# Two expert ramps reordered: stage loads ahead of rows, statistics and routing moved, warm-up matmuls added

### Which function is being tuned?

```python
x = x + jnp.tanh(g_xattn[0]) * _L0_xattn_ref(_layernorm(x, axis=-1), ctx_1024, ctx_1024, ...)
x = x + jnp.tanh(g_ffn[0]) * _L0_ffn_ref(_layernorm(x, axis=-1), L0_ffn_centroids, ...)
x = x + jnp.tanh(g_xattn[1]) * _L1_xattn_ref(_layernorm(x, axis=-1), ctx_1024, ctx_1024, ...)
x = x + jnp.tanh(g_ffn[1]) * _L1_ffn_ref(_layernorm(x, axis=-1), L1_ffn_wg_red, L1_ffn_wg, ...)
...
assign = jnp.argmax(aff, axis=1)                      # layer 0: ReLU experts, hidden width 512
h = jax.nn.relu(jnp.einsum('etd,efd->etf', xn, w1) + b1[:, None, :])
y = x[None, :, :] + jnp.einsum('etf,edf->etd', h, w2) + b2[:, None, :]
...
indices_s = jnp.argmax(gates, axis=1)                 # layer 1: GELU experts, hidden width 512
h = jax.nn.gelu(x @ w1[e] + b1[e], approximate=False)
out = out + mask * (h @ w2[e] + b2[e])
```

### What does the change do?

- SyncE reads the first eight expert numbers at once and issues all eight stage loads, then reads the first 13 block numbers and issues the 13 row loads; before, three stage loads went first and five were issued between the rows.
- Layer 0's statistics of groups 6 and 7 are made in two steps of their own. Its last two early scatters are issued in the last attention step, ahead of that step's power operation, and more late scatters go ahead of the last power operation in both layers.
- The early table is no longer a block of its own on VectorE: its operations stand between the four residual operations of the same step.
- On VectorE the routing of the last batch moves: in layer 1 ahead of the expert loop, in layer 0 behind the second transposed tile; ranks on TensorE move from turn -1 to turn 0.
- TensorE runs extra matmuls of 512 columns, whose result nobody reads, ahead of each expert loop: two in layer 0 and four in layer 1.

```diff
@@ -47,9 +47,9 @@
     NB = len(BATCHES)
     BMAX = GT
     EARLY = 4
-    STATS = (((3, 4), (5,), (6, 7)), ((2, 3, 4), (5, 6), (7,)))
-    NS, NR, NO = 8, 16, 8
-    SCATTERS = (((3, 0),) * 6, ((0, 2), (2, 1), (3, 1), (3, 1), (3, 1), (3, 0)))
+    STATS = (((3, 4), (5,), (), (6,), (7,)), ((2, 3, 4), (5, 6), (7,)))
+    NS, NR, NO, NF = 8, 16, 8, 8
+    SCATTERS = (((3, 0),) * 5 + ((5, 0),), ((0, 2), (2, 1), (3, 1), (3, 1), (3, 1), (3, 0)))
     CHUNK = 13
     LATER = ST - CHUNK
     assert D == P and S * 2 == P and GT * TILES == P and ST % CHUNK == 0 and BATCHES[EARLY][1] - (E - 1) == CHUNK
@@ -252,17 +252,17 @@
                 def wait_table(s):
                     sp.wait_ge(s_eid, 2 * l + (1 if s < CHUNK else 2))
 
-                def load_stage(s):
+                def load_stage(s, known=None):
                     wait_table(s)
-                    expert = load_table(sp, eid, s, 1, E - 1)[0]
+                    expert = load_table(sp, eid, s, 1, E - 1)[0] if known is None else known[s]
                     if l == 1 or s >= NS:
                         sp.wait_ge(s_yb, l * ST + s - NS + 1)
                     sp.dma_start(stage[s % NS][:, :], t[f"EX_{l}"][bass.ds(expert * P, P), :]
                                  ).then_inc(s_stage[s % NS], 16)
 
-                def load_rows(s):
+                def load_rows(s, known=None):
                     wait_table(s)
-                    block = load_table(sp, blk, s, 1, DUMMY)[0]
+                    block = load_table(sp, blk, s, 1, DUMMY)[0] if known is None else known[s]
                     if s == 0:
                         for i in range(4):
                             sp.wait_ge(s_sc[i], 16 * (l + 1) * BATCHES[EARLY][1] // 4)
@@ -280,12 +280,15 @@
                     end = load_table(sp, tot_i, e, 1, E * REGION * P - P)[0]
                     sp.dma_start(sorted_rows[l][bass.ds(end, P), :], pad_rows[:, :]).then_inc(s_fill, 16)
 
-                for s in range(3):
-                    load_stage(s)
+                wait_table(0)
+                experts = load_table(sp, eid, 0, NS, E - 1)
+                for s in range(NF):
+                    load_stage(s, experts)
+                blocks = load_table(sp, blk, 0, CHUNK, DUMMY)
                 for s in range(CHUNK):
-                    load_rows(s)
-                    if s + 3 < NS:
-                        load_stage(s + 3)
+                    load_rows(s, blocks)
+                    if s % 2 and NF + s // 2 < NS:
+                        load_stage(NF + s // 2, experts)
                 sp.wait_ge(s_toti, l + 1)
                 for e in range(E):
                     fill_pad(e)
@@ -402,9 +405,10 @@
 
             def tail(l, gone):
                 early = BATCHES[EARLY][1]
-                scatter_rows(l, gone, max(early, (NB - 3) * GT))
+                middle = max(early, (NB - (1, 2)[l]) * GT)
+                scatter_rows(l, gone, middle)
                 pow_b(l, NB - 1)
-                scatter_rows(l, max(early, (NB - 3) * GT), TILES)
+                scatter_rows(l, middle, TILES)
 
             def scatter_out(l, s):
                 pool.wait_ge(s_out, l * ST + s + 1)
@@ -527,7 +531,7 @@
                     if (l, i) == (0, 0):
                         act.activation(half_g[:, :], tanh_g[:, 2:3], ACT.Copy, scale=0.5)
                     b = batch_after(i - 1)
-                    if b is not None:
+                    if b is not None and (l, b) != (0, NB - 2):
                         columns(l, b)
 
             def next_gate():
@@ -565,6 +569,8 @@
                             act.wait_ge(s_add, s - 1)
                         act.activation(x2b[s % 2][:, :], r[:, 0:D], ACT.Identity, bias=r[:, C3:C3 + 1],
                                        scale=r[:, C2:C2 + 1]).then_inc(s_x2, 1)
+                    if (l, s) == (0, 0):
+                        columns(0, NB - 2)
                     if (l, s) == (0, 3):
                         columns(0, NB - 1)
 
@@ -778,38 +784,53 @@
                 link(dve.reciprocal(grec[:, sl], gsum[:, sl]))
                 dve.tensor_scalar(ROW[:, sl, C4], grec[:, sl], tanh_g[:, 3:4], None, ALU.mult).then_inc(s_cols, 1)
 
-            def residual(l, i):
+            def residual(l, i, table):
 
                 part = tiles_of(i)
                 dve.wait_ge(s_PV, n(l, i))
                 pO4 = pO[:, :, 0:2 * VW].rearrange("p b (j c) -> p b j c", j=2)
                 two = rden[:, part].rearrange("p (b j) -> p b j", b=2)
-                link(dve.reciprocal(two, pO4[:, :, :, VW - 1]))
+                recip = mark(dve.reciprocal(two, pO4[:, :, :, VW - 1]))
                 if (l, i) == (0, 0):
                     dve.wait_ge(s_xz, 1)
-                for j in range(GT):
+                te = [1, CHUNK, E]
+
+                def row(j):
                     tt = i * GT + j
-                    ins = dve.scalar_tensor_tensor(ROW[:, tt, 0:D + E], pO4[:, j // 2, j % 2, 0:D + E], rden[:, tt:tt + 1],
-                                                   X[:, tt, 0:D + E], ALU.mult, ALU.add)
-                ins.then_inc(s_x1, 1)
-
-            def early_table(l):
...
+                    return dve.scalar_tensor_tensor(ROW[:, tt, 0:D + E], pO4[:, j // 2, j % 2, 0:D + E], rden[:, tt:tt + 1],
+                                                    X[:, tt, 0:D + E], ALU.mult, ALU.add)
+                if table:
+                    dve.wait_ge(s_full, l + 1)
+                    made = mark(dve.tensor_scalar(full_i[:, :], fcnt_i[:, :], 7, None, ALU.logical_shift_right))
+                after(recip)
+                row(0)
+                if table:
+                    after(made)
+                    made = mark(dve.tensor_copy(full[:, :], full_i[:, :]))
+                row(1)
...
+                row(3).then_inc(s_x1, 1)
+                if table:
+                    after(made)
+                    after(ends)
+                    made = mark(dve.tensor_tensor(fjump[:, :, :], fpast[:, :, :], fskip[:, :].unsqueeze(1).to_broadcast(te),
+                                                  ALU.mult))
+                    ends = mark(dve.reduce_sum(eid_f[:, 0:CHUNK], fpast[:, :, :], X_AXIS))
+                    after(made)
+                    made = mark(dve.reduce_sum(blk_f[:, 0:CHUNK], fjump[:, :, :], X_AXIS))
+                    after(ends)
+                    dve.tensor_scalar(eid[:, 0:CHUNK], eid_f[:, 0:CHUNK], float(E - 1), None, ALU.min)
+                    dve.tensor_scalar(taken_end[:, 1:E + 1], fend[:, :], float(CHUNK), None, ALU.min).then_inc(s_taken, 1)
+                    after(made)
+                    dve.tensor_tensor(blk[:, 0:CHUNK], blk_f[:, 0:CHUNK], iota_s[0:1, 0:CHUNK], ALU.add).then_inc(s_eid, 1)
 
             def early_taken(l):
 
@@ -849,8 +870,8 @@
                 stats_a(0, 0)
                 gate_columns()
                 shift_a(0, 0)
+                value_bias()
                 stats_a(0, 1)
-                value_bias()
                 shift_a(0, 1)
                 prep_query(1)
                 gate_norm()
@@ -887,20 +908,20 @@
                         evict_v(0, i + 1)
                     if b is not None:
                         route_slot(l, b)
-                        if b == EARLY + 1:
-                            early_table(l)
                         if b == EARLY + 2:
                             early_taken(l)
+                    if l == 0 and 0 < i < G - 2:
+                        shift_a(0, i + 2)
                     for g in stats_in_step(l, i):
                         if (l, g) != (0, 3):
                             stats_a(l, g)
-                    if i + 2 < G and (l, i) != (0, 0):
-                        shift_a(l, i + 2)
+                    if l == 1 and i + 2 < G:
+                        shift_a(1, i + 2)
                     if (l, i) == (0, 1):
                         gate_scale()
-                    if b is not None:
+                    if b is not None and (l, b) != (0, NB - 2):
                         route_columns(l, b)
-                    residual(l, i)
+                    residual(l, i, b == EARLY + 1)
 
             def make_hat(l, s):
                 at = l * ST + s
@@ -954,6 +975,8 @@
                     after(part_of_out[s])
                     dve.bn_aggr(ob[s % NO][:, XM:XM + 2], bnO[s % 2][:, :]).then_inc(s_out, 1)
 
+                if l == 1:
+                    route_pick(1, NB - 1, NB - 2)
                 for i in range(-4, ST + 1):
                     if i + 4 < ST:
                         make_hat(l, i + 4)
@@ -963,15 +986,16 @@
                         out_stats(i - 2)
                     if 0 <= i - 1:
                         make_out(i - 1)
-                    if i == -3:
-                        route_pick(l, NB - 1, NB - 2 if l == 1 else None)
-                    if i == -1:
+                    if i == -2 and l == 0:
+                        route_columns(0, NB - 2)
+                        route_pick(0, NB - 1)
```

(33 more changed lines are left out.)

### What does the profiler show before the change?

How to read it: one execution, slowest core, us unless ns; L and a number is a source line. 1 busy time by engine, 2 the same in 40 slices (tenths; PEclk the granted TensorE clock), 3 DMA queues, 4 the chain that set the end, 5 groups by cost and what they waited for, 6 DMA issues and landing times.

```text
span 308.7 us, 8451 instructions
## 1 busy us (share of the span) xinstructions
PE 265.2 (86%) x2192; PEld 234.3 (76%) x2192; DVE 216.1 (70%) x1074; ACT 188.6 (61%) x602; POOL 181.3 (59%) x208
## 2 busy tenths in 40 slices
PE   7898699834999999999988897884499999999990
PEld 7666477523989999999975655553399999999990
DVE  3899878954497889888775697788648465665550
ACT  2777679640677879788807887762075656666640
POOL 6255888751777745555635358885177757455553
PEclk9999989995699999999999999997569999999997
DMA  7996110146778998998129001115767798998700
GB/s 200 342 408 274 35 45 31 50 157 173 197 207 243 284 266 245 273 257 240 37 53 245 0 17 44 50 49 167 209 174 212 227 288 244 277 262 257 228 24 0
DMA packets 39966, 53.97 MB, mean 175 GB/s; under 512 B 5707, under 2 KB 26321, under 8 KB 39664
## 3 DMA queue, kind: packets, MB, share of 16 engines
q1 hardware_dynamic: 35088, 43.94, 49.4%
q0 software_dynamic: 4544, 9.09, 8.2%
q10 hardware_dynamic: 288, 0.40, 0.5%
HBM read 43.00 MB, written 11.36 MB: 176 GB/s over the span
## 4 chain that ended last, share of the span: by engine, by line
PE 55%; DVE 13%; POOL 11%; issue 10%; DMA 3%; ACT 3%; POOLq 1%; SPq 1%; DVEq 0%; ACTq 0%
PE bank L1212 22%; PE pO L1223 21%; POOL sorted_rows L379 8%; PE bank L1200 3%; PE bank L1039 2%; DVE ROW L792 2%; POOL ROW L368 2%; DMA sorted_rows<-ROW,slot 2%; DMA rows<-sorted_rows 2%; DVE bnB L684 2%; PE pO L1150 2%; PE pO L1039 1%; ACT xn L480 1%; POOL rA L327 1%; PE pO L1095 1%
## 5 line engine op out<-in xcount | busy, mean ns | idle before, releaser
L558 ACT ACTIVATE hT<-bank,stage 128x128 f32<-128x128 f32 x312 | 88.3, 366 | 29.3 <-PE bank L1212 27.8
L1212 PE MATMUL bank<-rT,stage 128*128 128x128 f32 x624 | 88.8, 288 | 0.0
L1223 PE MATMUL pO<-W,hT 128*128 x624 | 83.1, 278 | 0.0
L1212 PEld LDWEIGHTS bank<-rT,stage 128*128 128x128 f32 x624 | 80.7, 202 | 0.8 <-DVE rT L927 0.4
L1223 PEld LDWEIGHTS pO<-W,hT 128*128 128x128 f32 x624 | 76.9, 195 | 0.3 <-issue 0.3
L379 POOL DMA_INDIRECT sorted_rows<-ROW,slot x64 | 63.3, 989 | 20.5 <-issue 19.9
L413 POOL DMA_INDIRECT out_dram<-ob,rows x39 | 37.9, 972 | 27.0 <-DVE ob L946 18.3
L413 POOL DMA_INDIRECT x_rows<-ob,rows x39 | 37.9, 971 | 26.5 <-DVE ob L955 17.4
L911 DVE TENSOR_SCALAR hat<-rows 128x128 f32<-128x128 f32 x78 | 27.6, 354 | 25.4 <-DMA rows<-sorted_rows 24.2
L368 POOL TENSOR_TENSOR ROW<-pinB,minus_half 128x8 f32<-128x8 f32 (+1 forms) x16 | 21.8, 1360 | 30.4 <-DVE pinB L730 30.3
L1200 PE MATMUL bank<-ident,hat 128*128 128x128 f32 x78 | 23.0, 295 | 13.4 <-DVE hat L911 13.0
(11 more groups left out here) (180 smaller groups left out, 421.1 us busy)
## 6 DMA issues: line engine op xcount, KB each, us to landing
stage<-in_EX_dram SPq DMA_DIRECT2D x78, 323.0 KB
rows<-sorted_rows SPq DMA_DIRECT2D x78, 72.0 KB, 3.2
W<-in_W_dram SPq DMA_DIRECT2D x2, 2048.0 KB, 13.6
X<-x_rows SPq DMA_DIRECT2D x8, 276.0 KB, 5.1
X<-in_x_dram SPq DMA_DIRECT2D x8, 256.0 KB, 6.4
ctxT<-in_ctxT_dram SPq DMA_DIRECT2D x8, 256.0 KB, 6.6
sorted_rows<-pad_rows SPq DMA_DIRECT2D x18, 72.0 KB
sorted_rows<-ROW,slot POOLq DMA_INDIRECT x64, 2.4
```

The source lines that it names most:

```text
L558: ins = act.activation(hT[s % 3][:, part], pH[s % 3][:, part], func, bias=stage[s % NS][:, F + c:F + c + 1])
L1212: ins = pe.matmul(pH[s % 3][:, part], stage[s % NS][:, part], rT[s % 3][:, :], start=True, stop=True)
L1223: ins = pe.matmul(pO[:, s % 2, 0:D], hT[s % 3][:, c * P:(c + 1) * P], W2[l][:, bass.ds(experts[l][s] * F + c * P, P)], start=c == 0, stop= ...
```

### How fast was the old version?

| what | value |
|---|---|
| median of 3 runs | 310.01 us (309.21 to 311.75) |
| the profiled execution | 310.53 us, its span 308.7 us |
| TensorE matmul busy | 265.2 us, 86% of the span |
| VectorE busy | 216.1 us, 70% |
| ScalarE busy | 188.6 us, 61% |
| GpSimd busy | 181.3 us, 59% |
| chain that ended last | TensorE 55%, VectorE 13%, GpSimd 11%, issue 10%, DMA 3%, ScalarE 3% |
| granted TensorE clock, whole span | 0.937 of full speed |

### What was predicted before the run?

The tensor engine was taken as the limit only in the expert stages' steady part; in both ramps it waits for rows, then runs at half clock. 310.0 - 4.5 (layer 0) - 2.5 (layer 1) = 303.0 us, range 297.5 to 308.5.

### What happened to the run time?

New time over old: 1.0122, so slower.

| | before | after |
|---|---|---|
| median | 310.64 us (309.21 to 311.75, 4 runs) | 314.93 us (313.68 to 319.42, 4 runs) |
| ratio | | 1.0122, 95% interval 1.0076 to 1.0168 |
| profiled execution, its span | 310.53 us, 308.7 us | 319.42 us, 317.3 us |
| TensorE busy | 265.2 us | 273.1 us |
| VectorE / ScalarE / GpSimd busy | 216.1 / 188.6 / 181.3 us | 215.5 / 188.8 / 182.2 us |

The change made the kernel slower by 1.2%.

The account below looks back on a forecast made before the run.

Parts of the forecast that it names:

- Rows gain about 1 us: Layer 0's ramp: last two early scatters sent some 2.7 us sooner; rows gain about 1 us, the ramp about 3.5.
- Row 0 lands perhaps 3 us later: Layer 1's ramp: five more stage loads, 1.6 MB, ahead of row 0 delay its landing by perhaps 3 us.
- Four warm-ups have raised the clock: Layer 1, before the first products: extra matmuls lift TensorE's clock, helping make the ramp about 5.5 us shorter, 2.5 net.
- routing out of the way: Layer 1's ramp: moved routing no longer holds up the work, part of the ramp's 5.5 us shortening, 2.5 net.
- The sum of the ramps: Both ramps between attention and expert stages: 4.5 us gained in layer 0 and 2.5 us net in layer 1.
- Off the ramps ... about as much: Outside the ramps: statistics split into two power operations cost GpSimd about 0.6 us; the woven table returns about as much.
- The way to a slower end: Both layers: rows queue behind eight stage loads, 4 us late each, clock recovers no earlier; 313 us, slower given 0.10.

### Why was the prediction wrong?

303.0 us was forecast, in a range of 297.5 to 308.5; the kernel took 314.93, 1.2% more than before. The main cause is the order of the loads. With it undone alone, three stage loads ahead of the rows and five between them, the changed kernel took 309.9 us (0.9975 of before, against 1.0122 for the change and 1.0186 for its repeat); put alone into the kernel before, the new order took it to 313.4 us (1.0078). Times below that are "after the last turn" count from the transposes of the probabilities in the last step of attention, where a ramp begins.

- **"Rows gain about 1 us" in layer 0: this step failed.** Sending the last early scatter ahead of the power operation was to bring the rows sooner, and it did leave sooner, 1.0 us after the last turn instead of 4.3. But 8 x 323 KB, 2.6 MB, had gone out from 0.45 us before that turn. The scatter landed after 5.90 us instead of 2.27, and row 0, issued behind the eight loads on the same queue, took another 3.79. So row 0 was used 11.0 us after the last turn, 8.7 before. The landing of row 0 itself was slow in layer 0 of the changed kernel only (3.79, 5.34 in a second trace); with eight loads ahead in the kernel before, where they went out 1.9 us sooner against the turn, it was used 1.85 us after its issue, and the scatter's 5.07 us made the delay. With three loads ahead, and the stage loads starting at the same moment (64.43 against 64.44), row 0 was used at 72.04, 7.2 us after the turn, and there the gain forecast is found; with eight, at 75.86. The contention was named in the prediction and sized too small: 3.8 us of delay where the sum had netted a gain. The Trainium skill, in "DMA: Bandwidth & Descriptors", section "Queues, rings and completion order", says that each DMA engine takes the descriptors of one ring in order and goes round between the queue rows packet by packet. The trace fits both: the row loads, on SyncE's queue with the stages, landed late behind them, and the scatters, on GpSimd's, were slowed from 2.27 to 5.90 us; single packets were not looked at.
- **"Row 0 lands perhaps 3 us later" in layer 1: right in kind, too small.** From the last turn to the first normalised rows it took 5.5 us before (211.56 to 217.09) and 11.9 after (217.62 to 229.47): 6.3 us more. Of these, 2.1 went by before row 0 was issued (5.8 us after the turn instead of 3.7, eight loads being issued first) and 4.2 between its issue and its use. With three loads ahead it took 7.3 (214.35 to 221.67).
- **"Four warm-ups have raised the clock": they raised it, and no gain of it is shown.** The granted clock was 1.00 from 222 to 226 us, but then TensorE was idle for 5.08 us waiting for rows, and the first products ran at 0.50. The Trainium skill, in "TensorE: Matmul & The Clock Gate", part 1, says that the slow state is the default and that activity lifts it; the windows agree in both directions. Once rows come on time the ramp of layer 1 ends no sooner for the clock: with both faults mended it was 23.5 us with the warm-ups at clock 1.00 and 22.6 us without them at 0.50 to 0.59 until 226 us, one trace each. The kernels took 307.5 and 308.5 us, 0.9854 and 0.9925 of before, with intervals that meet.
- **Missing from the sum: what the moved power operation now waits for.** The prediction took "routing out of the way" as a gain and did not follow GpSimd's order of work. In layer 0 the last power operation, whose result VectorE's routing of the last batch needs, was put behind eight late scatters, four of which need columns that ScalarE writes only after its first tile. Its input was there at 80.1, it started at 87.42, VectorE stood still for 3.84 us, no rows were normalised meanwhile, TensorE was idle for 3.05 us and its clock fell to half once more (the next second product took 1.72 us, 1.06 at full clock). With the loads' order mended VectorE still stood still for 3.27 us; moving the power operation ahead of those scatters besides took that wait away, the ramp of layer 0 from 28.1 to 25.0 us and the whole kernel from 0.9975 to 0.9854 of before. Moved alone it gave 1.0071, an interval that still meets that of the change.
- **The sum of the ramps.** 4.5 and 2.5 us of gain were forecast; all lengths here are of one trace each. The ramps came out 3.3 us longer (27.7 to 31.1) and 2.0 us longer (25.0 to 27.0). With both faults mended they were 2.7 and 1.5 us shorter than before, 25.0 and 23.5, and the kernel took 307.5 us. So about 60% of the forecast gain of the ramps is there. What makes it was not taken apart: the scatters sent sooner, the routing moved, and rows and loads issued about 0.55 us apart instead of 0.82, the tables being read at once.
- **"Off the ramps ... about as much": not confirmed.** Attention of layer 0 reached its last turn at 62.7 and 62.2 us in two traces with the old code and at 62.9 to 66.3 us, 64.5 on the mean, in six with the new. The six hold the same code up to there, so a spread of 3.4 us comes with one code, and two traces of the old are few to set against it; which of the moved statistics or the woven table costs time, if any, was not tried. One effect is in the trace: the first stage load went out 2.3 us before the last turn in the kernel before (60.44 and 62.73) and 0.45 us before it after (64.44 and 64.89), while the last early scatter moved 3.3 us towards the turn from the other side. So the burst of loads and the last scatters, 6.6 us apart before, were 1.5 us apart. Even with three loads ahead the scatter then took 3.89 us and not 2.27. This fits the smaller loss that eight loads ahead cost in the old kernel alone (313.4 us, 1.0078), but no run tried the early table by itself.
- **The way to a slower end was half right.** The prediction's rival had rows behind all eight loads in both layers, 4 us late each, and a clock that does not recover earlier; it was priced at 313 us, and a time slower by over 1% was given 10%. The late rows came true. The clock did recover earlier: the first second product took 1.06 us in both ramps after, 1.43 and 1.88 before, and the warm-ups of layer 1 were over 4.4 us before its first rows. The second fault was the power operation instead. The trace of the kernel before held the warning: 2.6 MB at the 233 GB/s of the steady part is 11 us, and only 9.1 us lay between the first stage load and row 0 in layer 0 (60.44 to 69.54), 6.4 in layer 1 (208.88 to 215.26).

### What carries over to other kernels?

Before a prefetch is put ahead of a small load that a chain waits for, divide its bytes by the rate of the busy stretch and set that beside the time until the small load is issued; what is left over lands on the chain, and on every transfer that must land before it. Here, as an estimate, the 11 us that eight loads take at 233 GB/s end 3.5 us behind the issue of row 0 in layer 0 of the kernel after, and it landed after 3.79 us; with the eight loads alone in the kernel before they end ahead of that issue, and row 0 was used 1.85 us after it. When an operation is moved on an in-order engine, list what each operation now ahead of it waits for, not only what it waits for itself. A clock raised by idle work is worth something only if the real work follows without a gap.

### What did the runs show of the hardware?

- A 72 KB indirect scatter landed, in layer 0, in 2.27 us where three stage loads were done, in 3.89 to 4.47 us where three had gone out 1.5 us ahead of it, and in 5.07 to 5.90 us with eight in flight, although it runs on another queue than the loads. In layer 1 of the kernel after, the DMA share stood at 1.00 and 326 to 345 GB/s in such a stretch.
- Without the warm-ups, at half clock until the first products were made, the ramp of layer 1 was no longer (22.6 us) than with them at full clock (23.5 us), one trace each: at full clock TensorE waited 0.25 and 0.80 us for VectorE in the turns that followed.
